# Gated MLP and experts unrolled, with biases in one product, and softmax steps of pairwise attention moved back

### What is the reference?

```python
def _L2_attn_ref(x, Wq, Wk, Wv, w_mlp, b_mlp):        # pairwise attention
    Q, K, V = x @ Wq.T, x @ Wk.T, x @ Wv.T
    Qg = Q.reshape(B, L, 1, G, Dg)                    # G = 2 groups, Dg = 32
    Kg = K.reshape(B, 1, L, G, Dg)
    attn = jnp.einsum('bqkgd,d->bqkg', jax.nn.relu(Qg - Kg), w_mlp) + b_mlp[0]
    attn = jax.nn.softmax(jax.nn.relu(attn), axis=2)
    return jnp.einsum('bqkg,bkdg->bqdg', attn, V.reshape(B, L, Dg, G)).reshape(B, L, d_att)

def _L2_ffn_ref(x, W1, b1, Wg, bg, Wd, bd):           # gated MLP, 8 outputs, one chosen
    H = jax.nn.gelu(x @ W1 + b1, approximate=False)   # 64 -> 256
    probs = jax.nn.softmax(H @ Wg + bg, axis=-1)
    assign = jnp.argmax(probs, axis=-1)
    for e in range(8):
        out = out + jnp.where((assign == e)[:, None], probs[:, e:e + 1] * (H @ Wd[e] + bd[e]), 0.0)

def _L3_ffn_ref(x, Wg, bg, W1, b1, W2, b2):           # 8 experts, two chosen
    top_w, top_i = jax.lax.top_k(x @ Wg + bg, 2)
    w_dense = jnp.sum(jax.nn.one_hot(top_i, 8) * jax.nn.softmax(top_w)[..., None], axis=1)
    for e in range(8):
        h = jax.nn.gelu(x @ W1[e] + b1[e], approximate=False)
        out = out + w_dense[:, e:e + 1] * (h @ W2[e] + b2[e])
```

### What does the change do?

In pairwise attention the order of the queues changes: VectorE starts the softmax of the pair before after four differences of the running pair and not after three, and adds out and normalises one difference later; the transposes of the probabilities and the weighting come in the next pair. In the gated MLP and the experts the hardware loops, the GpSimd copies and the credits of semaphores go. All groups are unrolled; the next group's transpose, copy, hidden product and rating stand between the outputs of the running one; `g` of the gated MLP has two buffers. The bias products go: the chosen weights are transposed once a group, and one product with a block-diagonal bias tile gives all biases. The gate's own bias is added by VectorE.

```diff
 # pairwise attention, TensorE
                 score(r, 0)
                 if r >= 2:
-                    weigh(r - 2)
+                    turn_probs(r - 2)
                 score(r, 1)
...
                 score(r, 2)
+                if r >= 2:
+                    weigh(r - 2)
...
                 score(r, 4)
-                if r >= 1:
-                    turn_probs(r - 1)
                 score(r, 5)
 # pairwise attention, ScalarE
                 relu(r, 1)
+                if r >= 2:
+                    copy_probs(r - 2)
...
+                    copy_qk(r + 1)
+                relu(r, 4)
                 if r >= 1:
                     exponential(r - 1)
...
                 relu(r, 5)
-                if r >= 1:
-                    copy_probs(r - 1)
 # pairwise attention, VectorE
                 subtract(r, 2)
+                subtract(r, 3)
                 if r >= 1:
                     centred(r - 1)
-                subtract(r, 3)
+                subtract(r, 4)
                 if r >= 2:
                     add_out(r - 2)
-                subtract(r, 4)
+                subtract(r, 5)
                 if r >= 1:
                     normalised(r - 1)
-                subtract(r, 5)
 # gated MLP, TensorE (output has two products for each q, and no bias product)
+            def turn_chosen(n):
+                pe.wait_ge(chosen_ready, n + 1)
+                pe.wait_ge(x_ready, min(n + 2, NG))
+                nc.tensor.transpose(ps[0:G * E2, C_AT:C_AT + T], chosen[:, n % 2, :, :].rearrange("t q e -> t (q e)"), m.ident[0:T, 0:T]).then_inc(chosen_turned, 1)
+
+            def bias(n):
+                pe.wait_ge(chosenT_ready, n + 1)
+                nc.tensor.matmul(ps[0:T, B_AT:B_AT + G * D], chosenT[:, :], bd[:, :], start=True, stop=True).then_inc(bias_ready, 1)
...
+            for n in range(NG):
+                output(n, 0)
+                if n + 1 < NG:
+                    turn_x(n + 1)
+                output(n, 1)
+                if n + 1 < NG:
+                    hidden(n + 1)
+                output(n, 2)
+                turn_chosen(n)
+                output(n, 3)
+                if n + 1 < NG:
+                    rate(n + 1)
+                bias(n)
 # gated MLP, ScalarE
+            for n in range(NG):
+                exponential(n)
+                if n + 1 < NG:
+                    copy_x(n + 1)
+                    gelu(n + 1)
+                copy_chosen(n)
 # gated MLP, VectorE (choose as before, with the addition of bg at its head)
+            for n in range(NG):
+                choose(n)
+                for q in range(G):
+                    take(n, q)
+                group = m.h[:, n * (G * D):(n + 1) * (G * D)]
+                step(nc.vector.tensor_tensor(group, group, y[:, :], ALU.add))
+                dve.wait_ge(bias_ready, n + 1)
+                nc.vector.tensor_tensor(group, group, ps[0:T, B_AT:B_AT + G * D], ALU.add).then_inc(bias_read, 1)
 # experts, TensorE
+            for n in range(NG):
+                for e in range(E2):
+                    if e + 1 < E2:
+                        hidden(n, e + 1)
+                    elif n + 1 < NG:
+                        hidden(n + 1, 0)
+                    if e == 1:
+                        turn_share(n)
+                    if e == 2:
+                        bias(n)
+                    if e == 3 and n + 1 < NG:
+                        turn_x(n + 1)
+                    if e == 5 and n + 1 < NG:
+                        rate(n + 1)
+                    output(n, e)
 # experts, ScalarE
+            for n in range(NG):
+                for e in range(E2):
+                    gelu(n, e)
+                    if e == 1:
+                        copy_share(n)
+                    if e == 4 and n + 1 < NG:
+                        copy_x(n + 1)
+                    if e == 6 and n + 1 < NG:
+                        exponential(n + 1)
 # experts, VectorE (choose and divide are the softmax of the two highest gates)
+            for n in range(NG):
+                group = m.h[:, n * (G * D):(n + 1) * (G * D)]
+                for e in range(E2):
+                    take(n, e)
+                    if e == 3:
+                        dve.wait_ge(bias_ready, n + 1)
+                        nc.vector.tensor_tensor(group, group, ps[0:T, B_AT:B_AT + G * D], ALU.add).then_inc(bias_read, 1)
+                        dve.wait_ge(bias_read, n + 1)
+                    if e == 5 and n + 1 < NG:
+                        choose(n + 1)
+                    if e == 6 and n + 1 < NG:
+                        divide(n + 1)
```

More of the change, by code:

```diff
@@ L1968, in _ @@
                 relu(r, 3)
+                if r + 1 < NP:
+                    copy_qk(r + 1)
+                relu(r, 4)
                 if r >= 1:
@@ L2086, in _ @@
         def _(pool):
[L2087 to L2090, removed]
+            nc.gpsimd.memset(xT[D:ROWS_PE, :, :], 0.0).then_inc(cleared, 1)
+            pool.wait_ge(cleared, 1)
+            nc.gpsimd.memset(chosenT[:, :], 0.0).then_inc(cleared, 1)
         @block.tensor
         def _(pe):
-            pe.wait_ge(weights, 112)
[L2095 to L2120, removed]
@@ new lines, in turn_x, with hidden @@
+            def turn_x(n):
+                if n >= 1:
+                    pe.wait_ge(x_ready, n)
+                if n >= 2:
+                    pe.wait_ge(chosenT_ready, n - 1)
+                for q in range(G):
+                    at = (n * G + q) * D
+                    ins = nc.tensor.transpose(ps[0:D, X_BANK + q * T:X_BANK + (q + 1) * T], m.xn[:, at:at + D], m.ident[0:T, 0:T])
+                ins.then_inc(x_turned, 1)
+            def hidden(n):
+                pe.wait_ge(x_ready, n + 1)
+                if n >= 1:
+                    pe.wait_ge(act_ready, n)
+                for k in range(2):
+                    ins = nc.tensor.matmul(ps[:, H_BANK + 512 * k:H_BANK + 512 * k + GT], w1[:, k * 128:(k + 1) * 128], xT[:, n % 2, :], start=True, stop=True)
+                ins.then_inc(hidden_ready, 1)
@@ new lines, in rate @@
+            def rate(n):
+                pe.wait_ge(act_ready, n + 1)
+                if n >= 1:
+                    pe.wait_ge(logits_read, n)
+                if n >= 2:
+                    pe.wait_ge(bias_read, n - 1)
+                for q in range(G):
+                    for k in range(2):
+                        ins = nc.tensor.matmul(ps[0:T, R_BANK + q * E2:R_BANK + (q + 1) * E2], g[:, n % 2, k, q * T:(q + 1) * T], wg[:, k * E2:(k + 1) * E2], start=k == 0, stop=k == 1)
+                ins.then_inc(rated, 1)
@@ new lines, in output @@
+            def output(n, q):
+                if n >= 1:
+                    pe.wait_ge(y_read, (n - 1) * G + q + 1)
+                at = Y_BANK + 512 * q
+                for k in range(2):
+                    ins = nc.tensor.matmul(ps[0:T, at:at + 512], g[:, n % 2, k, q * T:(q + 1) * T], wd[:, k * E2 * D:(k + 1) * E2 * D], start=k == 0, stop=k == 1)
+                ins.then_inc(y_ready, 1)
+            def turn_chosen(n):
+                pe.wait_ge(chosen_ready, n + 1)
+                pe.wait_ge(x_ready, min(n + 2, NG))
+                nc.tensor.transpose(ps[0:G * E2, C_AT:C_AT + T], chosen[:, n % 2, :, :].rearrange("t q e -> t (q e)"), m.ident[0:T, 0:T]).then_inc(chosen_turned, 1)
@@ L2122, in _, with copy_x @@
         @block.scalar
         def _(act):
-            act.sem_inc(act_ready, 1)
-            act.wait_ge(weights, 112)
[L2126 to L2137, removed]
+            def copy_x(n):
+                act.wait_ge(x_turned, n + 1)
+                if n >= 2:
+                    act.wait_ge(hidden_ready, n - 1)
+                nc.scalar.activation(xT[0:D, n % 2, :], ps[0:D, X_BANK:X_BANK + GT], ACT.Copy).then_inc(x_ready, 1)
@@ new lines, in gelu, with exponential @@
+            def gelu(n):
+                act.wait_ge(hidden_ready, n + 1)
+                if n >= 2:
+                    act.wait_ge(y_ready, (n - 1) * G)
+                for k in range(2):
+                    ins = nc.scalar.activation(g[:, n % 2, k, :], ps[:, H_BANK + 512 * k:H_BANK + 512 * k + GT], ACT.Gelu, bias=b1[:, k:k + 1])
+                ins.then_inc(act_ready, 1)
+            def exponential(n):
+                act.wait_ge(centre_ready, n + 1)
+                nc.scalar.activation(exps[:, :, :], centre[:, :, :], ACT.Exp).then_inc(exp_ready, 1)
@@ L2139, in _ @@
         @block.vector
         def _(dve):
[L2141 to L2144, removed]
-            dve.wait_ge(weights, 112)
[L2146 to L2171, removed]
-                        dve.wait_ge(y_read, n * G + q + 1 + G)
-                        step(nc.vector.tensor_reduce(y[:, q * D:(q + 1) * D], prod[:, q % 2, :].rearrange("t (e d) -> t d e", d=D), X, ALU.add))
-                    group = m.h[:, bass.ds(n * (G * D), G * D)]
-                    nc.vector.tensor_tensor(group, group, y[:, :], ALU.add)
-                step.end(NG // 2)
@@ new lines, in _, with choose @@
```

(176 more changed lines are left out.)

138 lines of the change are left out of this document (70 added, 68 removed).

### What did one profiled run look like?

One profiled execution on the slowest core, in us unless ns is written; L12 is line 12 of the kernel. 1 busy time (PEld: TensorE's weight loads), 2 busy tenths in 40 slices (PEclk: granted clock), 3 DMA queues, 4 the chain that ended last, 5 costly groups with the idle time before them and its releaser, 6 DMA issues. The chain is left out here.

```text
span 8561.5 us, 210993 instructions
## 1 busy us (share of the span) xinstructions
PE 6460.9 (75%) x90890; PEld 4549.1 (53%) x90890; DVE 4752.5 (56%) x10307; ACT 2851.9 (33%) x5019; POOL 97.4 (1%) x193
## 2 busy tenths in 40 slices
PE   4977776765788852376768588888888888888798
PEld 3346665655688841253224255555555555555576
DVE  4862323228887826415874566666666666666432
ACT  2433332320000020004652144444444444444333
POOL 0000000000000000000000000000000000000000
PEclk9975555557898955566667799999999999999899
DMA  1221111111110001000000000000000000000000
GB/s 32 94 71 38 41 44 34 41 34 58 39 31 16 12 4 46 18 0 1 1 5 0 7 2 2 2 2 2 2 2 2 2 2 2 2 2 2 10 0 7
DMA packets 136068, 152.41 MB, mean 18 GB/s; under 512 B 30950, under 2 KB 115870, under 8 KB 135070
## 3 DMA queue, kind: packets, MB, share of 16 engines
q1 hardware_dynamic: 133839, 137.71, 5.8%
q10 hardware_dynamic: 1359, 1.95, 0.1%
HBM read 77.32 MB, written 62.50 MB: 16 GB/s over the span
## 5 line engine op out<-in xcount | busy, mean ns | idle before, releaser
L2535 PE MATMUL ps<-pal_onehot,pal_gram 128*92 128x465 f32 (+1 forms) x1536 | 752.1, 571 | 105.4 <-DVE pal_onehot L2917 105.4
L2685 ACT ACTIVATE pal_rext<-ps 92x465 f32<-92x465 f32 (+1 forms) x768 | 425.2, 554 | 694.4 <-PE ps L2535 694.4
L2917 DVE TENSOR_SCALAR pal_onehot<-ps,pal_key_sb 92x465 f32<-92x465 f32 (+1 forms) x768 | 519.6, 690 | 222.5 <-PE ps L2527 222.5
L2555 PE MATMUL ps<-pal_rel,pal_w_sb 128*128 128x450 f32 (+1 forms) x768 | 454.6, 677 | 126.9 <-DVE pal_rel L2865 126.9
L2545 PEld LDWEIGHTS ps<-pal_onehot,pal_rext 128*51 128x51 f32 x15872 | 455.1, 140 | 172.5 <-ACT pal_rext L2685 81.9
L2545 PE MATMUL ps<-pal_onehot,pal_rext 128*51 128x45 f32 x15872 | 496.4, 230 | 63.7 <-ACT pal_rext L2685 37.4
L2560 PEld LDWEIGHTS ps<-pal_heads,pal_act 128*120 128x120 f32 x2944 | 375.9, 191 | 135.4 <-issue 127.2
L2695 ACT ACTIVATE pal_act<-ps,pal_b1s 128x450 f32<-128x450 f32 (+1 forms) x384 | 249.4, 649 | 558.7 <-PE ps L2555 558.3
L1048 PE MATMUL ps<-fr_terms,ident 123*123 123x192 f32 x2304 | 434.6, 353 | 0.0
L1052 PE MATMUL ps<-fr_terms,ident 123*123 123x192 f32 (+1 forms) x1560 | 331.3, 372 | 128.9 <-DVE fr_terms L1168 128.6
L1048 PEld LDWEIGHTS ps<-fr_terms,ident 123*123 123x123 f32 x2304 | 427.8, 206 | 0.0
(11 more groups left out here) (485 smaller groups left out, 12877.2 us busy)
## 6 DMA issues: line engine op xcount, KB each, us to landing
fw_fields<-fw_made SPq DMA_DIRECT2D x64, 460.0 KB
fs_xq<-fw_fields SPq DMA_DIRECT2D x32, 368.0 KB, 5.2
fr_z<-fw_z SPq DMA_DIRECT2D x32, 184.5 KB
fr_state<-fw_r SPq DMA_DIRECT2D x16, 369.0 KB
fs_xr<-fw_fields SPq DMA_DIRECT2D x32, 184.0 KB, 5.1
fs_xv<-fw_fields SPq DMA_DIRECT2D x32, 184.0 KB
fs_xw<-fw_fields SPq DMA_DIRECT2D x32, 184.0 KB, 3.0
fw_r<-fs_r SPq DMA_DIRECT2D x64, 92.0 KB, 2.8
```

The source lines that it names most:

```text
L2535: nc.tensor.matmul(ps[0:T, GATHER_AT[j % 2]:GATHER_AT[j % 2] + (u1 - u0) * KM], gram[:, :], onehot[:, h, u0 * KM:u1 * KM], start=True, sto ...
L2555: nc.tensor.matmul(ps[:, HIDDEN_AT[s % 2]:HIDDEN_AT[s % 2] + wide], w1[:, :], rel[:, s % 2, 0:wide], start=True, stop=True).then_inc(hidde ...
L2685: nc.scalar.activation(rext[0:T, h, u0:u1, 0:KM], ps[0:T, GATHER_AT[j % 2]:GATHER_AT[j % 2] + (u1 - u0) * KM].rearrange("t (s k) -> t s k" ...
L2917: nc.vector.tensor_scalar(onehot[0:T, h, u0 * KM:u1 * KM], ps[0:T, SPREAD_AT[j % 2]:SPREAD_AT[j % 2] + (u1 - u0) * KM], key[:, 0:1], None, ...
```

### How fast was the old version?

| what | value |
|---|---|
| time, median of 3 runs | 8557.95 us (8554.78 to 8573.15) |
| profiled execution | 8563.27 us, span 8561.5 us |
| mean TensorE clock granted, whole span | 0.802 |
| pairwise attention, 3940 to 4450 us | PE 362.29, DVE 409.68, ACT 316.71 us busy; clock 0.67 |
| gated MLP, 4477 to 4826 us | PE 291.23, DVE 153.57, ACT 76.08 us busy; clock 0.79 |
| experts, 8056 to 8540 us | PE 451.06, DVE 151.68, ACT 180.34 us busy; clock 0.96 |

### What was expected?

VectorE was taken to bound pairwise attention and the changed gated MLP, TensorE the experts. Savings of 55, about 150 and 95 us sum to 300 us, giving 8258 us, range 8200 to 8325.

### Faster or slower?

The edit saved 3.2% of the run time.

The changed kernel takes 8290.06 us (median of 3 runs, 8281.58 to 8298.72) against 8557.95 us: a ratio of 0.9683, 95% interval 0.9659 to 0.9706, 268 us less. The profiled execution took 8290.06 us, with a span of 8287.2 us and a mean TensorE clock of 0.816.

The account below looks back on a forecast made before the run.

Parts of the forecast that it names:

- The sum of 300 us: Whole kernel: savings of 55 us in pairwise attention, about 150 in the gated MLP and 95 in the experts, giving 8258 us.
- Gated MLP: 150 us forecast: Gated MLP: 22 us for each of 16 groups, set by TensorE, falls to VectorE's pace, saving 16 x 9.3 us.
- The pace: Gated MLP: VectorE's 9.6 us busy per group plus two additions, the exponential wait and gaps, about 12.5 us.
- The condition that the clock holds: Gated MLP: TensorE, needing about 10.5 us per group at the upper clock, keeps up with VectorE if that clock holds.
- Experts: 95 us forecast: Experts, set by TensorE at clock 0.96: dropped bias products and work moved behind running products save 95 us.
- The bias term: Experts: dropping one third of the output instructions saves about 0.65 us of each expert's 3.23 us, 83 us in all.
- The mis-sized term: Experts: next group's transpose and copy behind running products gain about 2 us a group; the exponential gives back about 1.2 us.
- Pairwise attention: 55 us forecast: Pairwise attention, 32 pairs in 476 us: 55 of VectorE's 74.7 us wait for the turned scores is saved.
- one more difference covers most of the wait: Pairwise attention: one more 1.6 us difference ahead of the softmax's first step covers most of the 2.4 us wait per pair.
- the 0.3 us per pair taken: Pairwise attention: the exponential, now later, may cost VectorE 0.3 us.
- The other side: Experts: small transposes, exponentials and table loads lower TensorE's clock, costing 240 us, ending about 8710 us; slower by over 0.2%: 0.03.

### Why was the prediction right, and where its terms were off?

The forecast was faster, 8258 us in a range of 8200 to 8325; 8290.06 us came. The sum of 300 us was close to the 268 us measured because its terms missed both ways, and that is luck: two stages gained 19.0 and 20.2 us more than forecast, one gained 29.4 us less, and one that had no term lost 37.6 us.

**Main cause.** The gated MLP lost 169.0 us and the experts 115.2 us, by two separate savings: the bias products that went, and the unrolled form that works one group ahead. With the bias products left out of the old loops, the gated MLP took 267.5 us in place of 348.2 and the experts 391.8 in place of 479.5. With the groups unrolled and worked ahead but the old bias products kept, they took 223.2 and 430.3 us. Both together gave 179.2 and 364.3 us. The look-ahead is the larger part in the gated MLP (125.0 us alone, the bias products 80.7), the bias products in the experts (87.7 alone, the look-ahead 49.2).

**Gated MLP: 150 us forecast, 169.0 measured; right in kind.** TensorE set the pace of the looped stage and VectorE sets it now. The pace was taken as 12.5 us per group and is 179.2 / 16 = 11.2 us; VectorE is busy 127.79 of 140 us in the middle of the stage, and its wait for the output products fell from 70.0 to 4.5 us. The condition that the clock holds was met: 0.79 before, 1.00 in those 140 us. Unrolled with all bias products it was 0.98, and 0.80 in the old loops without them, so the rise came with the unrolled form: TensorE waited 41.1 us for the Gelu and 17.9 us for the copy in those loops, and 1.1 us and not at all in that unrolled kernel. The Trainium skill says in "TensorE: Matmul & The Clock Gate", Part 1 ("What's actually happening"), that "the default state is throttled, and activity releases the throttle"; this stage agrees, with 291 of 349 us busy at 0.79 and 169 of 180 us busy at 0.98. Not every stretch here agrees: in the palette attention one of 23 us, busy throughout, ran at 0.50. The two savings overlap: alone they add to 205.7 us, and together they gave 169.0. By the rows, VectorE's pace is what stops them: with the bias products still there TensorE was busy for 222.88 of 224 us, and without them VectorE hardly waits. No run made VectorE faster.

**Experts: 95 us forecast, 115.2 measured.** The bias term was well sized: 0.65 us per expert was taken, and 87.7 us / 128 = 0.69 us came when the products alone went from the old loops. The mis-sized term is the look-ahead, taken as 2 us a group gained and 1.2 us given back to the exponential, some 12 us in all. The look-ahead gave 115.2 - 87.7 = 27.5 us on top of the bias products, and 49.2 us alone. The two savings overlap here too, and the bias products are worth less once the groups are worked ahead: 430.3 - 364.3 = 66.0 us. The one bias product (9.5 us), the transposes it needs (3.9 us) and the exponential's stall (9.3 us, nothing with the old bias products in place) add to 22.7 us, about the difference of 21.7. The exponential with its two table loads did stall TensorE, but for 9.3 us over 15 groups, 0.6 us each. The gain of the look-ahead lies at the old boundary between groups, where transpose, copy and rating each waited for the one ahead, and where the first copy of a loop pass loaded a table (1.28 us): TensorE waited 18.5 us there for the copy and does not wait for it now, and the stage's clock rose from 0.96 to 1.00. How much each of these gave was not parted. The Trainium skill, "ScalarE: Activation LUTs", "What ACT_TABLE_LOAD costs", gives a load as about 1283 ns; the rows here have a mean of 1283 ns. The Trainium skill, "ScalarE: Activation LUTs", "Table sets: the hidden batching unit", counts copy among the functions of every set, and in the unrolled stage, where a copy follows a Gelu, no load stands ahead of the copies.

**Pairwise attention: 55 us forecast, 25.6 measured; the failed step is that one more difference covers most of the wait.** VectorE's wait for the turned scores fell from 74.7 to 38.8 us only. The gain stands in every profile: the four with the old order have 468.9 to 482.1 us, the three with the new order as it stands 449.1 to 449.9. The change also puts the transposes of the probabilities ahead of those of the scores, so that what VectorE waits for comes later too. By the kernel that puts the scores first again (below), this order is 17.8 of the 38.8 us; the rest was not traced to a cause. VectorE was also busy for 390 of 475 us before, so that 85 us were idle and not only the 74.7. TensorE's clock rose from 0.68 to 0.76 in the stage; its share in the gain was not parted. The later exponential cost more than the 0.3 us per pair taken: VectorE's wait for it rose from 1.7 to 16.0 us, 0.5 us per pair. Putting the scores' transposes first again, with nothing else altered, cut the wait for them to 21.0 us, but the stage grew from 449.9 to 496.4 us: ScalarE waited 84.3 us for the probabilities ahead of its next Relus, VectorE 39.6 us for the exponential and 38.3 us, where it had not waited before, for the weighted values, and TensorE's clock was 0.64 in place of 0.76. The wait belongs to a ring of three queues; it can be moved round it more easily than removed.

**Palette attention: nothing forecast, 37.6 us lost.** The step that failed is one the sum did not name: that code which the change leaves alone keeps its time. This stage went from 3029.5 to 3067.1 us, in stretches of some 23 us in which TensorE, busy throughout, ran at 1.2 GHz. One of them began after a pause of TensorE of 1.55 us; one sequence before, the same work with a pause of 1.54 us brought the clock down too, but for some 3 us. The changed kernel has six such stretches, the kernel before none. With the stage of the changed kernel started later, by four clears of 3.47 us on VectorE, it took 3048.2 us in the one profile taken. The same clears, and eleven of them, in the kernel before gave 3030.5 and 3037.3 us. So the loss is not a fixed price of the change, but four unrolled kernels had 3046.7 to 3070.2 us and four looped ones 3029.5 to 3041.1 us. Why they differ was not settled, nor whether it is the kernel or the single execution: each has one profile, and whole times of one kernel differ by up to 73 us.

**The other side** (pauses amid the experts would bring the clock down and the time to 8710 us) did not come: the clock of the experts rose from 0.96 to 1.00, and the time in which TensorE was idle there shrank from 30 us of 480 to 9.5 us of 365.

### What carries over to other kernels?

A constant added through a product of ones costs a product of its own for each output, here as long as each weight product (687 and 719 ns a record in the gated MLP); where the outputs are weighted and summed afterwards, one product of the weights with a table of constants per group replaces them (76.4 us of records became 10.3 in the gated MLP, with 3.9 us of transposes on TensorE and 6.2 us of additions on VectorE). When two savings act on one stage, work out the pace of the engine that takes over: it caps their sum, by the rows of the gated MLP at 169.0 us of 205.7. And when a step is moved back in one queue to hide its wait, see that what it waits for isn't moved back in another queue by the same edit.

### What did the runs show that was not expected?

An unchanged stage of 3030 us differed by up to 40.7 us (3029.5 to 3070.2) between kernels in which its code is the same, one execution of each, through stretches of TensorE at its lower clock under full load. That is more than the whole gain in the pairwise attention, so a small saving ahead of such a stage is read from its own stage in the trace and not from the total. A swap of two neighbouring groups of transposes cost 46.5 us, with the clock of the stage falling from 0.76 to 0.64.
